# Zero rows that fill the last contraction chunk of two down projections to 128

**Trace summary.** The page is one execution under the profiler, slowest core; times in us unless marked ns, Lnnn a source line. Parts: engine busy times, 40 slices in busy tenths (PEclk is TensorE's granted clock), DMA queues, the critical chain, the costliest instruction groups (busy, mean ns, idle before and its releaser), DMA issues. The chain is left out here.

```text
span 2133.7 us, 37837 instructions
## 1 busy us (share of the span) xinstructions
PE 1991.8 (93%) x12417; PEld 1723.2 (81%) x12417; DVE 1217.8 (57%) x2549; ACT 899.8 (42%) x1694; POOL 591.1 (28%) x970
## 2 busy tenths in 40 slices
PE   6997699999999999999999996599977999999997
PEld 4876588888888888888888885588866999889996
DVE  4997355555555555555555553354426677666673
ACT  3453233333333333333333332333115666666663
POOL 2555110111101111011110111210452555555453
PEclk9999799999999999999999997699998999999998
DMA  4343411011120211112112011775338888888883
GB/s 121 127 142 115 150 36 70 34 69 65 38 69 34 69 62 41 69 34 69 62 41 69 34 41 35 157 213 186 94 79 238 227 222 226 228 234 223 224 223 74
DMA packets 144574, 242.40 MB, mean 114 GB/s; under 512 B 42160, under 2 KB 95760, under 8 KB 139408
## 3 DMA queue, kind: packets, MB, share of 16 engines
q1 hardware_dynamic: 125840, 197.86, 30.4%
q0 software_dynamic: 18688, 43.96, 9.4%
HBM read 189.49 MB, written 52.28 MB: 113 GB/s over the span
## 5 line engine op out<-in xcount | busy, mean ns | idle before, releaser
L613 POOL TENSOR_TENSOR rs<-var,aminus_half 128x4 f32<-128x4 f32 (+2 forms) x128 | 129.1, 1009 | 935.2 <-DVE var L916 935.2
L730 PE MATMUL proj_ps<-aw_hi,hn 128*128 (+2 forms) x768 | 248.7, 405 | 18.7 <-DVE aw_lo L899 16.3
L730 PE MATMUL proj_ps<-aw_hi,o_t 128*128 (+3 forms) x768 | 250.9, 408 | 2.3 <-DVE o_t L951 2.3
L1878 PE MATMUL egu_ps<-ext_hi,ew_hi 128*128 128x256 f32 x840 | 239.3, 285 | 4.8 <-DVE ext_lo L1942 4.8
L1878 PE MATMUL egu_ps<-ext_hi,ew_lo 128*128 128x256 f32 x840 | 235.1, 280 | 0.0
L1878 PE MATMUL egu_ps<-ext_lo,ew_hi 128*128 128x256 f32 x840 | 235.0, 280 | 0.0
L730 PE MATMUL kv_ps<-aw_hi,hn 128*92 (+1 forms) x1024 | 191.6, 285 | 4.3 <-DVE aw_lo L899 4.3
L730 PEld LDWEIGHTS proj_ps<-aw_hi,hn 128*128 128x128 f32 (+1 forms) x768 | 136.5, 186 | 46.4 <-issue 20.0
L1926 DVE TENSOR_TENSOR ew_lo<-eraw,ew_hi 128x896 fp32r<-128x896 f32 x120 | 130.7, 1089 | 71.3 <-ACT ew_hi L1820 71.3
L1878 PEld LDWEIGHTS egu_ps<-ext_hi,ew_hi 128*128 128x128 f32 x840 | 158.4, 189 | 15.7 <-issue 10.5
L730 PEld LDWEIGHTS proj_ps<-aw_hi,o_t 128*128 128x128 f32 (+1 forms) x768 | 134.9, 185 | 33.8 <-DVE o_t L951 2.6
(11 more groups left out here) (221 smaller groups left out, 4918.6 us busy)
## 6 DMA issues: line engine op xcount, KB each, us to landing
hn<-normed_t SPq DMA_DIRECT2D x32, 1472.0 KB, 6.8
eraw<-in_L_ffn_w SPq DMA_DIRECT2D x120, 224.0 KB, 3.3
eraw<-in_L_ffn_w SPq DMA_DIRECT2D x120, 192.0 KB, 3.5
eraw<-in_L_ffn_w SPq DMA_DIRECT2D x90, 256.0 KB, 3.9
sxt<-normed_t SPq DMA_DIRECT2D x8, 1472.0 KB, 8.1
normed_t<-ht POOLq DMA_DIRECT2D x16, 512.0 KB, 4.0
normed_t<-fht SPq DMA_DIRECT2D x16, 512.0 KB, 4.0
xin<-in_x SPq DMA_DIRECT2D x16, 460.0 KB
```

The source lines that it names most:

```text
L613: pool.tensor_tensor(rs[0:R, s, :], var[0:R, s, :], minus_half[0:R, :], ALU.pow)\
L730: mm = pe.matmul(out, lhs, rhs, start=start and n == 0, stop=stop and n == len(pairs) - 1)
L1878: mm = pe.matmul(gu_ps[:, m, k, :], lhs, rhs[:, i, c, :], start=c == 0 and q == 0, stop=c == KC - 1 and q == 2)
```

**Timings so far.**

| | before |
|---|---|
| time, median of 3 | 2133.89 us |
| profiled execution: time, span | 2135.42 us, 2133.7 us |
| TensorE matmul busy, share of the span | 1991.8 us, 93% |
| TensorE weight load busy | 1723.2 us, 81% |
| VectorE, ScalarE, GpSimd busy | 57%, 42%, 28% |
| down matmuls, shared (96 of each of 3 products) | from 1390.6 to 1587.7 us |
| down matmuls, experts (240 of each of 3 products) | from 1628.1 to 2118.7 us |
| idle before shared down, ended by "issue" | 11.5 us, 31 times |
| idle before expert down, ended by "issue" | 11.0 us, 30 times |
| idle before expert gate and up, ended by "issue" | 10.5 us, 29 times |
| GpSimd idle before an expert block's store, at 1953 us | 1.94 us, ended by ScalarE's copy of y |

**Reference program.**

```python
out = jax.nn.silu(xf @ sw1) * (xf @ sw3) @ sw2                      # shared: 512 -> 448 -> 512
routed_in = xf[token_idx] * top_scores_sorted[:, None]              # 2 experts a token
h = jax.nn.silu(jax.lax.ragged_dot(routed_in, w1, counts)) * jax.lax.ragged_dot(routed_in, w3, counts)
routed_out = jax.lax.ragged_dot(h, w2, counts)                      # 448 -> 512
out = out.at[token_idx].add(routed_out)
```

**Modification.** Both down projections use all 128 partitions in their last chunk too. The rows 64 to 127 of the last chunk of the high and low hidden values and of the high and low weights are set to zero by VectorE at the start of each stage; nothing else writes them. The four memsets of a stage count on the semaphore that the matmuls wait on for the low hidden values, so those waits grow by `PADS`.

```diff
+PADS = 4
 ...
-                        pe.wait_ge(hid_lo_done, MC * v + c + 1)
-                    h, hl = hid_hi[0:HCS[c], c, tok], hid_lo[0:HCS[c], c, tok]
+                        pe.wait_ge(hid_lo_done, PADS + MC * v + c + 1)
+                    h, hl = hid_hi[:, c, tok], hid_lo[:, c, tok]
                     for q, (lhs, rhs) in enumerate(((h, w2_hi), (hl, w2_hi), (h, w2_lo))):
-                        mm = pe.matmul(y_ps[0:R, j % 2, :], lhs, rhs[0:HCS[c], c, :], start=c == 0 and q == 0,
+                        mm = pe.matmul(y_ps[0:R, j % 2, :], lhs, rhs[:, c, :], start=c == 0 and q == 0,
 ...
         def _(dve):
+            for part in (hid_hi, hid_lo, w2_hi, w2_lo):
+                dve.memset(part[HCS[-1]:P, MC - 1, :].bitcast(F32), 0.0).then_inc(hid_lo_done, 1)
 ...
-                    pe.wait_ge(hid_lo_done, MC * r + c + 1)
+                    pe.wait_ge(hid_lo_done, PADS + MC * r + c + 1)
 ...
-                        h, hl = hid_hi[0:HCS[c], c, tok], hid_lo[0:HCS[c], c, tok]
+                        h, hl = hid_hi[:, c, tok], hid_lo[:, c, tok]
                         for q, (lhs, rhs) in enumerate(((h, w2_hi), (hl, w2_hi), (h, w2_lo))):
-                            mm = pe.matmul(y_ps[:, half, :], lhs, rhs[0:HCS[c], i, c, :], start=c == 0 and q == 0,
+                            mm = pe.matmul(y_ps[:, half, :], lhs, rhs[:, i, c, :], start=c == 0 and q == 0,
 ...
         def _(dve):
+            for part in (hid_hi[HCS[-1]:P, MC - 1, :], hid_lo[HCS[-1]:P, MC - 1, :], w2_hi[HCS[-1]:P, :, MC - 1, :],
+                         w2_lo[HCS[-1]:P, :, MC - 1, :]):
+                dve.memset(part.bitcast(F32), 0.0).then_inc(hid_lo_done, 1)
```

**Forecast.** The prediction took TensorE to bound the kernel in both the expert and shared parts. It summed 2133.9 - 11.7 (expert) - 8 (shared) = 2114.2 us, between 2111 and 2121 us.

**After the run.** The kernel now needs 0.81% less time.

The kernel with the zero rows takes 2117.01 us (median of 4 runs, 2111.79 to 2118.71); the kernel before, beside it, 2133.81 us (2131.98 to 2133.92). The ratio is 0.9919, with a 95% interval of 0.9901 to 0.9937: 16.8 us or 0.8% less.

What follows compares the result with a forecast made beforehand.

Steps and rivals of the forecast that it cites:

- A 64-row matmul costs what a 128-row one costs: Padding takes no matmul away; with 64 or 128 rows a matmul takes 0.39 us, one every 0.23 us.
- The gap is the shape's and not a semaphore's: Down products, inside one window's later token tiles: no wait on hid_lo there, so the operand shape causes the lost 0.20 us.
- It is the change of row count: Down products: turning from 128 to 64 rows loses 0.20 us, and turning back is counted the same.
- 11.7 us in the expert part: Expert blocks: one pair of row-count changes each, 30 blocks at about 0.39 us saved.
- 8 us in the shared part: Shared stage: a pair of row-count changes for each of 24 token tiles, 9.4 us in full, taken as 8.
- the first window: Shared stage: the unfilled first window, where, as in waits, some of the full 9.4 us saving would be lost.
- The memsets cost nothing: Start of both stages: the memsets run while VectorE waits for loads and should cost nothing.
- The accumulating stores and the weight traffic have room: Expert blocks: GpSimd idles 1.94 us a block, so a 0.39 us shorter period fits; weight traffic uses 0.85 of DMA engines.

**Why the prediction was right.**

The forecast was 2114.2 us; the same kernel measured 2117.0, 2114.4 and, with fewer zero rows, 2114.9 us. That the second comes within 0.2 us is luck, since medians of one kernel lie a few us apart; that the terms below came out is not. **The main cause is that a turn of TensorE between 128-row and 64-row operands leaves the weight load idle for 0.36 to 0.38 us and costs 0.2 us of pace, and the zero rows take all these turns away.** An expert block takes 16.38 us instead of 16.77.

- *A 64-row matmul costs what a 128-row one costs.* Right: the forecast read it from rows that show 64-row matmuls only at a turn, but those behind them start 0.23 to 0.24 us apart, as 128-row ones do, so the zero rows add no TensorE time.
- *The gap is the shape's and not a semaphore's.* Right. With the chunks reordered so that two 64-row chunks meet, and nothing padded, the kernel took 2133.01 us, 2.9 us less than before; with one more pair of turns in each expert block it took 2146.11 us, 10.1 us more.
- *It is the change of row count.* Right for 128 and 64, too wide as a rule: with only 8 zero rows in the expert part and 48 in the shared part, 72 and 112 rows, the gaps were gone as well and the kernel took 2114.94 us.
- *11.7 us in the expert part.* Right. From the first gate product to the last down product the traces without padding there show 503.5, 504.8 and 505.2 us, those with it 493.0, 492.7, 492.2 and 493.7: 504.5 less 492.9 makes 11.6. With the expert part padded alone, the whole kernel took 12.8 us less.
- *8 us in the shared part.* Nearly right. Between the first and the last shared down matmul the unpadded traces show 197.7, 199.9 and 197.6 us, the padded ones 190.2, 190.0, 193.4, 190.8 and 190.0: 198.4 less 190.9 makes 7.5. With the shared part padded alone the kernel took 8.1 us less. In a window without interleaved transposes 1.1 us of the full 1.2 came through, in one with them about 0.8; the first window, which the forecast had named as a place of loss, gave 1.0.
- *The memsets cost nothing.* Right: VectorE idled 1.52 and 5.91 us after them.
- *The accumulating stores and the weight traffic have room.* Right: the DMA engines' share is 0.86 to 0.91 where it was 0.85 to 0.88, GpSimd still idled 1.75 us before a block's store, and ScalarE's copy of y, which had waited for TensorE 25 times before, waited for the stores twice, 1.6 us in all.

The two parts sum to 19.1 us by the traces, against 19.7 forecast. The first comparison gave 16.8 us, a second one 21.5. The terms explain 19; the rest is movement of the kernel itself, for which the forecast had no term. In the two traces of the kernel before and the changed one the spans differ by 18.2 us: 7.5 from the shared part, 10.5 from the expert part, 1.7 because the shared part began earlier, less 1.5 between the parts and at the end. The first shared down matmul came between 1386.1 and 1390.6 us in traces of kernels with the same code up to there but for the memsets, and the first expert block took 11.5 to 12.9 us for the same gate and up products, depending on when the clock rose.

**What to carry to other kernels.**

Read the starts of the matmuls, not their durations: a contraction of 448 lost 0.39 us here in each expert block and each token tile, not by its 64 odd rows but by two turns, 128 to 64 and back. Avoid the turn, by zeros if need be (8 rows, 72 in all, were enough in the expert part), or at least let the odd chunks stand side by side. Where a product is split into high and low parts, use the free rows instead: low parts stacked under high ones took the kernel from 2136 to 2101.6 us (ratio 0.9836, 0.9821 to 0.9851), where the zeros alone reached 2114.4.

**What the hardware showed beyond that.**

- From 128 rows to 72 and back, and from 128 columns to 112 among 64-row operands, TensorE goes without a gap; of the turns tried, only those between 64 and 128 rows cost, 0.2 us each.
- After 20.5 us (before) and 21.6 us (after) of idling between the parts TensorE's granted clock was 0.50, the 1.2 GHz level, and in the changed kernel it was still there at 1611 us, more than 3 us into the gate products. The first gate and up products took 11.5 to 12.9 us in traces without help and 9.9 to 10.1 us later. Matmuls of the identity in the idle time brought it to 10.16 us; with 5.78 us of idle time behind them the clock fell back and the gain was lost.
- A transfer that repeats the 64 rows of weights, 128 KB more beside 2688 KB a block (about 5%), was free in the expert part (15.91 us a block as forecast), while the version that cast them twice on ScalarE ran at about 16.2 us a block, with TensorE waiting up to 0.6 us for the low part of its input. That ScalarE's cast causes this wait is inferred, not shown by a run of its own.
